# A mixture-of-experts stage on one core: another order of its tiles, one part of the weight split moved between engines, an earlier step in the first tile, and shared last additions

## The chip, the core and the metric

The kernel runs on one core of a Trainium2 chip. Its engines are TensorE (PE in the profile; PEld is its loading of weights), VectorE (DVE), ScalarE (ACT), GpSimd (POOL) and SyncE (SP), which issues all DMAs of the part discussed here. The time is the device time of one execution in microseconds (us).

## The reference

The input x has 128 batches of 32 positions with 256 features. Three residual layers follow one another:

```python
x = x + cross_attention(layernorm(x), ctx)        # 257 keys per batch
x = x + retention(layernorm(x))                   # one state per position, shared by all batches
x = x + ffn(layernorm(x))

def ffn(x):                                        # per batch, not per token
    h = tanh(x.mean(axis=1) @ W1 + b1); probs = softmax(h @ W2 + b2)
    top_p, top_i = top_k(probs, 3); w = top_p / top_p.sum()
    # for each batch b and each of its 3 experts e of 8:
    #   out[b] += w[b, e] * (gelu(x[b] @ Wa[e]) @ Wb[e])      Wa: 256 x 1024, Wb: 1024 x 256
```

All is float32. The third layer is 128 x 3 = 384 jobs of one batch (32 columns) and one expert each.

## The kernel before

The first third of the time goes to the two attention layers and the router. What the change touches is the expert stage, from about 331 us on, and the last stage after it.

**Tiles.** The jobs are sorted by expert and packed into 36 tiles: B tiles of 16 jobs (512 columns), M tiles of 8 (256 columns), S tiles of 4 (128 columns). There are 19 B, 9 M and 8 S, in the order of the string `ORDER`: S, then six times BBS, then seven B, nine M and one S. Which expert and which batches a tile has is known on the chip only; each engine loads the batch numbers of a tile into registers (`registers`, line 1056) before it copies or adds by them.

**Precision.** An S tile is multiplied in float32 with its own weights buffers. B and M tiles ("wide") are multiplied with three products of split numbers: a high part (rounded to fp32r) and a low part (the rest). So weights, inputs and hidden values of a wide tile are split first: the high part by ScalarE (`hi_part`, `high_x`, the first GELU of `gelu_wide`), the low part as a subtraction, by VectorE for inputs and hidden values (`low_x`, line 1198, and `h_lo`, line 1219), and for the weights by GpSimd and VectorE (`lo_part`, line 1045). The weights of a tile come in four parts: 0 and 1 are halves of Wa, 2 and 3 halves of Wb; each low part is an instruction on 128x1024 elements. They are loaded in the order `PARTS = (0, 2, 1, 3)`, and a part of the next tile is loaded into the one raw buffer only when the low part of the tile before is made.

**TensorE's order.** For a tile t it runs `up(t, 0)`, `down(t-1, 6)`, `up(t, 1)`, `down(t-1, 7)`, `up(t, 2)`, `down(t, 0)`, `up(t, 3)`, `down(t, 1)` and so on; where wide and S tiles meet, the last two downs of the tile before follow `up(t, 1)` together. `up` is line 1256 (wide) or 1265 (S), `down` is line 1283 or 1290. `down(t, fc)` of a wide tile waits for `h_lo` of the same fc; `up(t, 0)` of an S tile waits for its gathered columns (`own_ready`).

**The other engines, per wide tile t, while TensorE multiplies it.** They prepare the wide tile after it (called w+1) as well:

- ScalarE: for each fc the two GELU passes (lines 1154, 1155); after fc 2 the high part of the inputs, after fc 3 to 6 the high parts of weight parts 0, 2, 1, 3 (line 1127).
- VectorE: first the register loads for the tile before; for each fc `h_lo`; in fc 2 to 5 the weighted additions of the tile before (`combine`, line 1183); after fc 4 `low_x`; after fc 7 the low part of weight part 3.
- GpSimd: the low parts of weight parts 0, 2, 1 of w+1; then, if the next tile is an S, the gather of its columns (`gather_own`, line 1064, output cols_s); then the gather of the columns of the wide tile w+2 (output cols).

```python
            if w + 1 < len(WIDE):
                set_free(pool, w + 1)
                for k in PARTS[0:3]:
                    lo_part(pool, w + 1, k)
            if t + 1 < TILES and not is_wide(t + 1):
                gather_own(t + 1)
```

**The first tile** is an S. ScalarE makes the high part of the inputs of tile 1 (`high_x(0)`) before any GELU of tile 0. The weights of the additions (`slot_weights`, line 804 on TensorE, and `copy_weights`, line 840 on ScalarE) are made during tile 1. Two DMAs of 2 MB (`seed`, line 732, output acc) are issued between the weights of tile 1 and those of tile 2; the first additions wait for them.

**The last stage** (`finish`) turns the sum back into rows with 64 transposes on TensorE, VectorE adds them in 16 instructions of 128x512 (line 1346), and eight stores of 512 KB follow, each after two additions.

Of the kernel before, what the change touches and what calls it, by code (L numbers as in the profile page):

```python
# [5 lines left out]
F32 = mybir.dt.float32  # L6
I32 = mybir.dt.int32
F32R = mybir.dt.float32r
ALU = mybir.AluOpType
ACT = mybir.ActivationFunctionType  # L10
# [3 lines left out]
P = 128  # L14
B, T, D = 128, 32, 256
KEYS = 257
DC = D // P
# [12 lines left out]

KINDS = "BMS"
SIZE = dict(B=16, M=8, S=4)
ORDER = "S" + "BBS" * 6 + "B" * 7 + "M" * 9 + "S"
NUM = {k: ORDER.count(k) for k in KINDS}
BASE = dict(B=0, M=NUM["B"] * SIZE["B"], S=NUM["B"] * SIZE["B"] + NUM["M"] * SIZE["M"])
NSLOT = sum(NUM[k] * SIZE[k] for k in KINDS)
# [21 lines left out]
PAD = SIZE["S"] * T  # L58
# [7 lines left out]
def wait_for(eng, sem, count):  # L66

    if isinstance(count, int) and count <= 0:
        return
    eng.wait_ge(sem, count)  # L70
# [10 lines left out]
def turn(pe, out, rows, identity):  # L81

    return pe.transpose(out, rows, identity)  # L83
# [897 lines left out]
def experts(nc, new, m, psum, wa, wb, x3_out, route):  # L981
# [10 lines left out]
    for i in range(2):  # L992
# [19 lines left out]
    cols_ready, cols_rest, own_ready, x_hi, x_lo, added, up_done, gelu_done, h_lo, down_done = (  # L1012
        sem("e_" + n) for n in ("cols_ready", "cols_rest", "own_ready", "x_hi", "x_lo", "added", "up_done", "gelu_done",
                                "h_lo", "down_done"))
    m.added = added

    size = lambda t: SIZE[ORDER[t]]
    is_wide = lambda t: ORDER[t] != "S"
# [7 lines left out]
    def part_of(k, a, b):  # L1026

        return a[:, :, k * FF // 2:(k + 1) * FF // 2] if k < 2 else b[:, (k - 2) * FC // 2:(k - 1) * FC // 2, :]
# [9 lines left out]
        q = w % 2  # L1038
        copy(part_of(k, wa_s[q][0], wb_s[q][0]), part_of(k, raw_a, raw_b)).then_inc(w_hi[k], 1)

    def lo_part(eng, w, k):

        eng.wait_ge(w_hi[k], w + 1)
        q = w % 2
        eng.tensor_tensor(part_of(k, wa_s[q][1], wb_s[q][1]), part_of(k, raw_a, raw_b),  # L1045
                          part_of(k, wa_s[q][0], wb_s[q][0]).bitcast(F32), ALU.subtract).then_inc(w_lo[k], 1)

    def plan_of(eng, t):

# [46 lines left out]
    def on_pool(pool):  # L1096
        POOL = mybir.EngineType.Pool

        def gather_own(t):
            if own_of(t) > 0:  # L1100
                before = [u for u in range(t) if not is_wide(u)][-1]
                pool.wait_ge(up_done, ups(before, FC - 1))
            gather(pool, POOL, t, cols_s, 0, SIZE["S"]).then_inc(own_ready, 1)

        def gather_wide(w, count):
            wait_for(pool, x_hi, w)
            wait_for(pool, x_lo, w)
            gather(pool, POOL, WIDE[w], cols, 0, count).then_inc(cols_ready, 1)

        pool.wait_ge(m.xn_copied, m.xn_copies)  # L1110
        gather_own(0)
        gather_wide(0, SIZE["B"] // 2)
        for k in (2, 3):
            lo_part(pool, 0, k)
        gather_wide(1, SIZE["B"])
        for w, t in enumerate(WIDE):
            if w + 1 < len(WIDE):
                set_free(pool, w + 1)
                for k in PARTS[0:3]:
                    lo_part(pool, w + 1, k)  # L1120
            if t + 1 < TILES and not is_wide(t + 1):
                gather_own(t + 1)
            if w + 2 < len(WIDE):
                gather_wide(w + 2, size(WIDE[w + 2]))

    def on_act(act):
        copy = lambda o, i: act.activation(o, i, ACT.Copy)  # L1127

        def high_x(w):
            n, q = size(WIDE[w]) * T, w % 2  # L1130
            act.wait_ge(cols_ready, w + 1)
            if w == 0:
                act.wait_ge(cols_rest, 1)
            set_free(act, w)
            copy(x_s[q][0][:, :, 0:n], cols[:, :, 0:n]).then_inc(x_hi, 1)

        def high_w(w, k):
            set_free(act, w)
            hi_part(act, w, k, copy)

        def gelu_own(t, fc):
            act.wait_ge(up_done, ups(t, fc))
            if fc >= 4:
                act.wait_ge(down_done, downs(t, fc - 4))
            elif t > 0:
                act.wait_ge(down_done, downs(t - 1, fc + 4))
            act.activation(own_h[fc % 4][:, :], psH[fc % 4][:, 0:NS], ACT.Gelu_apprx_tanh).then_inc(gelu_done, 1)

        def gelu_wide(t, fc):
            n = size(t) * T  # L1150
            hidden = psH[fc % 4][:, 0:n]
            act.wait_ge(up_done, ups(t, fc))
            act.wait_ge(down_done, downs(t, fc - 4) if fc >= 4 else downs(t - 1, fc + 4))
            act.activation(h_s[fc % 4][0][:, 0:n], hidden, ACT.Gelu_apprx_tanh).then_inc(gelu_done, 1)  # L1154
            act.activation(hidden, hidden, ACT.Gelu_apprx_tanh).then_inc(gelu_done, 1)  # L1155

        high_x(0)
        for fc in range(FC):
            gelu_own(0, fc)
            if fc >= 4:  # L1160
                high_w(0, PARTS[fc - 4])
        route.parts["copy_weights"](act)
        for t in range(1, TILES):
            if not is_wide(t):
                for fc in range(FC):
                    gelu_own(t, fc)
                continue
            w = wide_of(t) + 1
            for fc in range(FC):
                gelu_wide(t, fc)  # L1170
                if w < len(WIDE) and fc == 2:
                    high_x(w)
                if w < len(WIDE) and 3 <= fc < 7:
                    high_w(w, PARTS[fc - 3])

    def on_dve(dve):
        DVE = mybir.EngineType.DVE
# [29 lines left out]
        for t in range(1, TILES + 1):  # L1207
            n = size(t - 1)
            v = registers(dve, DVE, t - 1, 0, n)
            if t == TILES or not is_wide(t):  # L1210
                begin_combine(t - 1)
                for piece in range(PIECES):
                    combine(t - 1, v, piece)
                continue
            w = wide_of(t) + 1
            for fc in range(FC):
                hi, lo = (h[:, 0:size(t) * T] for h in h_s[fc % 4])
                dve.wait_ge(gelu_done, gelus(t, fc))
                dve.tensor_tensor(lo, psH[fc % 4][:, 0:size(t) * T], hi.bitcast(F32), ALU.subtract).then_inc(h_lo, 1)  # L1219
                if fc == 2:  # L1220
                    begin_combine(t - 1)
                if 2 <= fc < 2 + PIECES:
                    combine(t - 1, v, fc - 2)
                if fc == 4 and w < len(WIDE):
                    low_x(w)
                if fc == 7 and w < len(WIDE):
                    lo_part(dve, w, PARTS[3])

    def on_pe(pe):
        def bank_free(t, fc):  # L1230
# [63 lines left out]
        for t in range(TILES):  # L1294
            other = t > 0 and is_wide(t) != is_wide(t - 1)
            for fc in range(FC):
                up(t, fc)
                if t > 0 and fc < 2 and not other:
                    down(t - 1, FC - 2 + fc)
                if t > 0 and fc == 1 and other:  # L1300
                    down(t - 1, FC - 2)
                    down(t - 1, FC - 1)
                    if t == 1:
                        route.parts["slot_weights"](pe)
                if fc >= 2:
                    down(t, fc - 2)
        for fc in (FC - 2, FC - 1):
# [5 lines left out]
def finish(nc, new, m, psum, out_v):  # L1313

    sem = new.sem
    G, BUF = 4, 4
    STEPS = NG // G
    X3_STORES = 8
    turned, summed = (sem("f_" + n) for n in ("turned", "summed"))
    x3_of = lambda i: m.x3_back_rows[:, i * G * D:(i + 1) * G * D]  # L1320

    def on_pool(pool):
        pass

    def on_act(act):
        pass

    def on_pe(pe):
        pe.wait_ge(m.added, PIECES * TILES)
        for i in range(STEPS):  # L1330
            for h in range(2):
                wait_for(pe, summed, 2 * (i - BUF) + h + 1)
                for g in range(2):
                    for dc in range(DC):
                        o, c = g * D + dc * P, PAD + (i * G + 2 * h + g) * P
                        last = turn(pe, psum[2 * (i % BUF) + h][:, o:o + P], m.acc[:, dc, c:c + P], m.ident[:, :])
                last.then_inc(turned, 1)

    def on_dve(dve):
        for i in range(STEPS):  # L1340
            if i % 2 == 0:
                dve.wait_ge(m.x3_back[i // 2], 16)
            for h in range(2):
                dve.wait_ge(turned, 2 * i + h + 1)
                x3 = x3_of(i)[:, 2 * h * D:2 * (h + 1) * D]
                dve.tensor_tensor(x3, psum[2 * (i % BUF) + h][:, :], x3, ALU.add).then_inc(summed, 1)  # L1346

    def on_sp(sp):
        for i in range(STEPS):
            sp.wait_ge(summed, 2 * i + 2)  # L1350
            sp.dma_start(out_v[:, i * G:(i + 1) * G, :], x3_of(i).rearrange("p (g d) -> p g d", d=D)) \
                .then_inc(m.x3_stored, 16)
        sp.wait_ge(m.x3_stored, 16 * (X3_STORES + STEPS))

    return Stage(on_pool, on_sp, on_pe, on_act, on_dve)

class Room:
# [8 lines left out]
    def sem(self, name):  # L1368
        return self.sems.enter_context(self.nc.semaphore(name))
# [93 lines left out]
```

## Time and profile before

| | us |
|---|---|
| median of 3 runs | 944.15 (943.17 to 944.69) |
| the profiled execution's own time | 943.0 |
| its span, first to last instruction | 941.1 |
| TensorE busy | 872.7 (93%) |
| VectorE, ScalarE, GpSimd busy | 531.3, 537.6, 398.6 |

The span is 1.9 us shorter than the time of the same execution, which is 1.15 us below the median. In the rows below, a timeline row gives the start from the beginning of the span, the length, engine, line, operation, output and inputs, shape and count; a bracket at its end gives the idle time of the engine before it and what ended it. Matmuls overlap, so that their rate is read from start to start.

### The profile page before, as it was taken

The numbers are of one execution on the slowest core, as the hardware profiler recorded it, in microseconds if no ns is written. First come the engines' busy times: TensorE is split into PE (matmuls) and PEld (weight loads), VectorE is DVE, ScalarE is ACT, GpSimd is POOL, SyncE is SP. The second block draws the span as 40 slices with busy tenths as digits, with TensorE's granted clock in tenths as the row PEclk, the third lists the DMA queues.
The fourth block names the chain that finished last, engine by engine and source line by source line (L and its number), as shares of the span: only waits on it lengthen the run. The fifth ranks groups of instructions, "written<-read, shape, count | busy, mean of one in ns | idle before, by whom it ended". The sixth has DMA issues, their size and how long they took to land.

```text
span 941.1 us, 20456 instructions
## 1 busy us (share of the span) xinstructions
PE 872.7 (93%) x5882; PEld 732.2 (78%) x5882; DVE 531.3 (56%) x1367; ACT 537.6 (57%) x1063; POOL 398.6 (42%) x710
## 2 busy tenths in 40 slices
PE   6799999999973589999999999999999999999995
PEld 4577778777842378888888888888888888899995
DVE  2466666666649734536354545444466655677755
ACT  4365656666624646465656556464666666677750
POOL 3122222222217345454543535252555554578840
PEclk9999999999985779999999999999999999999999
DMA  8844454444203196252534243432223333355595
GB/s 286 266 153 151 151 152 153 149 158 162 83 1 134 57 394 221 91 179 91 171 99 146 102 135 112 136 107 74 89 90 107 100 109 102 124 179 162 160 296 192
DMA packets 97977, 137.01 MB, mean 146 GB/s; under 512 B 4066, under 2 KB 62562, under 8 KB 97634
## 3 DMA queue, kind: packets, MB, share of 16 engines
q1 hardware_dynamic: 97890, 136.00, 44.5%
q8 instruction: 36, 0.59, 0.3%
q14 instruction: 51, 0.42, 0.1%
HBM read 123.41 MB, written 8.39 MB: 140 GB/s over the span
## 4 chain that ended last, share of the span: by engine, by line
PE 63%; DVE 4%; issue 2%; ACT 0%; DVEq 0%; ACTq 0%
PE pair L1283 28%; PE pair L1256 27%; PE pair L1290 3%; PE pair L1265 3%; DVE x_rows L1346 1%; DVE bn L861 1%; DVE ret_q L852 1%; PE pair L83 1%; PE pair L749 0%; DVE pool_w L873 0%; DVEq L1056 0%; PE pair L741 0%; ACT ret_q L812 0%; DVE bn L865 0%; DVE x_all L856 0%
## 5 line engine op out<-in xcount | busy, mean ns | idle before, releaser
L1219 DVE TENSOR_TENSOR h_lo<-pair,h_hi 128x512 fp32r<-128x512 f32 (+1 forms) x224 | 132.2, 601 | 230.3 <-ACT pair L1155 226.4
L1045 POOL TENSOR_TENSOR wa_lo<-raw_a,wa_hi 128x1024 fp32r<-128x1024 f32 x54 | 136.9, 2535 | 211.1 <-ACT wa_hi L1127 211.1
L1154 ACT ACTIVATE h_hi<-pair 128x512 fp32r<-128x512 f32 (+1 forms) x224 | 118.6, 529 | 165.4 <-PE pair L1256 164.5
L1283 PE MATMUL pair<-h_hi,wb_hi 128*128 128x512 f32 (+1 forms) x448 | 160.4, 358 | 8.7 <-issue 8.7
L1256 PE MATMUL pair<-x_hi,wa_hi 128*128 128x512 f32 (+1 forms) x448 | 160.2, 357 | 0.0
L1256 PE MATMUL pair<-x_lo,wa_hi 128*128 128x512 f32 (+1 forms) x448 | 159.1, 355 | 0.0
L1283 PE MATMUL pair<-h_lo,wb_hi 128*128 128x512 f32 (+1 forms) x448 | 159.1, 355 | 0.0
L1256 PE MATMUL pair<-x_hi,wa_lo 128*128 128x512 f32 (+1 forms) x448 | 159.0, 355 | 0.0
L1283 PE MATMUL pair<-h_hi,wb_lo 128*128 128x512 f32 (+1 forms) x448 | 159.0, 355 | 0.0
L1155 ACT ACTIVATE pair<-pair 128x512 f32<-128x512 f32 (+1 forms) x224 | 118.0, 527 | 0.0
L1183 DVE SCALAR_TENSOR_TENSOR acc<-pair,slot_w,acc 128x64 f32 x408 | 90.6, 275 | 33.9 <-PE pair L1290 27.2
L1064 POOL COPY cols<-xnT 128x64 f32 x368 | 82.1, 276 | 48.5 <-issue 48.5
L1283 PEld LDWEIGHTS pair<-h_hi,wb_hi 128*128 128x128 f32 x448 | 84.7, 189 | 22.5 <-issue 10.6
L1256 PEld LDWEIGHTS pair<-x_hi,wa_lo 128*128 128x128 f32 x448 | 84.7, 189 | 12.0
L1283 PEld LDWEIGHTS pair<-h_hi,wb_lo 128*128 128x128 f32 x448 | 84.6, 189 | 11.9
L1256 PEld LDWEIGHTS pair<-x_lo,wa_hi 128*128 128x128 f32 x448 | 84.7, 189 | 11.5
L1256 PEld LDWEIGHTS pair<-x_hi,wa_hi 128*128 128x128 f32 x448 | 84.7, 189 | 11.5
L1283 PEld LDWEIGHTS pair<-h_lo,wb_hi 128*128 128x128 f32 x448 | 84.7, 189 | 11.4
L1045 POOL TENSOR_TENSOR wb_lo<-raw_b,wb_hi 128x1024 fp32r<-128x1024 f32 x29 | 80.5, 2779 | 14.1 <-ACT wb_hi L1127 14.1
L237 POOL TENSOR_SCALAR var_eps_b<-bn2b 128x1 f32<-128x1 f32 x32 | 7.1, 223 | 172.2 <-issue 87.6
L83 PE MATMUL pair<-ident,acc 128*128 128x128 f32 x576 | 74.2, 274 | 3.7 <-DVE acc L1183 1.7
L411 ACT ACTIVATE xnT<-pair 128x512 f32<-128x512 f32 x96 | 53.9, 597 | 29.2 <-PE pair L83 29.2
(203 smaller groups left out, 1388.6 us busy)
## 6 DMA issues: line engine op xcount, KB each, us to landing
acc<-in_ctx_dram SPq DMA_DIRECT2D x32, 1024.0 KB
raw_a<-in_L_ffn_Wa_dram SPq DMA_DIRECT2D x56, 512.0 KB, 3.6
raw_b<-in_L_ffn_Wb_dram SPq DMA_DIRECT2D x56, 512.0 KB, 3.9
own_a<-in_L_ffn_Wa_dram SPq DMA_DIRECT2D x16, 512.0 KB, 5.7
own_b<-in_L_ffn_Wb_dram SPq DMA_DIRECT2D x16, 512.0 KB, 6.6
x_all<-in_x_dram SPq DMA_DIRECT2D x8, 512.0 KB, 7.0
xnT<-in_ctx_dram SPq DMA_DIRECT2D x32, 128.0 KB
out_dram<-x_all SPq DMA_DIRECT2D x8, 512.0 KB, 3.0
```

Source lines behind the costliest of these rows:

```text
L83: return pe.transpose(out, rows, identity)
L411: copy = lambda o, i: act.activation(o, i, ACT.Copy)
L1045: eng.tensor_tensor(part_of(k, wa_s[q][1], wb_s[q][1]), part_of(k, raw_a, raw_b), part_of(k, wa_s[q][0], wb_s[q][0]).bitcast(F32), ALU.sub ...
L1064: last = eng.tensor_copy(dst[:, :, (first + j) * T:(first + j + 1) * T], m.xnT[:, :, ds(v[j], T)])
L1154: act.activation(h_s[fc % 4][0][:, 0:n], hidden, ACT.Gelu_apprx_tanh).then_inc(gelu_done, 1)
L1155: act.activation(hidden, hidden, ACT.Gelu_apprx_tanh).then_inc(gelu_done, 1)
L1183: last = dve.scalar_tensor_tensor(out=m.acc[:, :, ds(v[j], T)], in0=psZ_both[t % 2][:, :, j * T:(j + 1) * T], scalar=m.slot_w[:, slot_of(t ...
L1219: dve.tensor_tensor(lo, psH[fc % 4][:, 0:size(t) * T], hi.bitcast(F32), ALU.subtract).then_inc(h_lo, 1)
L1256: last = pe.matmul(out, wa_s[q][a][:, dc, fc * P:(fc + 1) * P], x_s[q][b][:, dc, 0:n], start=(k == 0), stop=(k == DC * len(TERMS) - 1))
L1265: last = pe.matmul(out, own_a[:, dc, fc * P:(fc + 1) * P], cols_s[:, dc, :], start=(dc == 0), stop=(dc == DC - 1))
L1283: last = pe.matmul(psZ[r][dc][:, 0:n], wb_s[q][a][:, fc, dc * P:(dc + 1) * P], h_s[fc % 4][b][:, 0:n], start=(fc == 0 and k == 0), stop=(f ...
L1290: last = pe.matmul(psZ[r][dc][:, 0:n], own_b[:, fc, dc * P:(dc + 1) * P], own_h[fc % 4][:, :], start=(fc == 0), stop=(fc == FC - 1))
```

## The change

The counts of B, M and S tiles stay; the order becomes S, BBMBBMB, then seven times BMBS. So every M tile now stands between two B tiles, and each S tile after the first follows a B.

Weight part 2 instead of part 3 has its low part made by VectorE, in two instructions of 128x512 after fc 6 and fc 7; GpSimd makes parts 0, 1, 3. ScalarE's copies in a tile become part 0 after fc 2, the inputs after fc 3, parts 2, 1, 3 after fc 4, 5, 6. In the first tile `high_x(0)` comes after the GELU of fc 2, `copy_weights` after that of fc 3, and `slot_weights` on TensorE ahead of the first down. In the last stage 4 of the 16 additions are made by ScalarE (copy out of PSUM) and GpSimd (addition).

```diff
-ORDER = "S" + "BBS" * 6 + "B" * 7 + "M" * 9 + "S"
+ORDER = "S" + "BBMBBMB" + "BMBS" * 7
...
-    def lo_part(eng, w, k):
+    def lo_part(eng, w, k, half=None):
 
         eng.wait_ge(w_hi[k], w + 1)
         q = w % 2
-        eng.tensor_tensor(part_of(k, wa_s[q][1], wb_s[q][1]), part_of(k, raw_a, raw_b),
-                          part_of(k, wa_s[q][0], wb_s[q][0]).bitcast(F32), ALU.subtract).then_inc(w_lo[k], 1)
+        cut = lambda t: t if half is None else t[:, half * t.shape[1] // 2:(half + 1) * t.shape[1] // 2, :]
+        last = eng.tensor_tensor(cut(part_of(k, wa_s[q][1], wb_s[q][1])), cut(part_of(k, raw_a, raw_b)),
+                                 cut(part_of(k, wa_s[q][0], wb_s[q][0])).bitcast(F32), ALU.subtract)
+        if half != 0:
+            last.then_inc(w_lo[k], 1)
...
                 set_free(pool, w + 1)
-                for k in PARTS[0:3]:
+                for k in (0, 1, 3):
                     lo_part(pool, w + 1, k)
...
-        high_x(0)
         for fc in range(FC):
             gelu_own(0, fc)
+            if fc == 2:
+                high_x(0)
+            if fc == 3:
+                route.parts["copy_weights"](act)
             if fc >= 4:
                 high_w(0, PARTS[fc - 4])
-        route.parts["copy_weights"](act)
...
-                if w < len(WIDE) and fc == 2:
+                if w < len(WIDE) and fc == 3:
                     high_x(w)
-                if w < len(WIDE) and 3 <= fc < 7:
-                    high_w(w, PARTS[fc - 3])
+                if w < len(WIDE) and fc in (2, 4, 5, 6):
+                    high_w(w, PARTS[(2, 4, 5, 6).index(fc)])
...
-                if fc == 7 and w < len(WIDE):
-                    lo_part(dve, w, PARTS[3])
+                if fc >= 6 and w < len(WIDE):
+                    lo_part(dve, w, 2, fc - 6)
...
-                    if t == 1:
-                        route.parts["slot_weights"](pe)
+                if t == 0 and fc == 2:
+                    route.parts["slot_weights"](pe)
                 if fc >= 2:
                     down(t, fc - 2)
...
+    BY_TWO = [k for k in range(2 * STEPS) if k % 4 == 2]
...
     def on_dve(dve):
+        for k in range(2 * STEPS):
+            if k not in BY_TWO:
+                dve.wait_ge(m.x3_back[k // 4], 16)
+                dve.wait_ge(turned, k + 1)
+                dve.tensor_tensor(x3_of(k), bank(k), x3_of(k), ALU.add).then_inc(summed, 1)
+
+    def on_act(act):
+        for n, k in enumerate(BY_TWO):
+            act.wait_ge(turned, k + 1)
+            wait_for(act, summed_too, n - 1)
+            act.activation(held(n), bank(k), ACT.Copy).then_inc(copied, 1)
+
+    def on_pool(pool):
+        for n, k in enumerate(BY_TWO):
+            pool.wait_ge(m.x3_back[k // 4], 16)
+            pool.wait_ge(copied, n + 1)
+            pool.tensor_tensor(x3_of(k), held(n), x3_of(k), ALU.add).then_inc(summed_too, 1)
```

## Rows read from the trace of the kernel before

**Rows 1.** Page, part 1: busy time of each engine, share of the span, instructions

```profile
PE 872.7 (93%) x5882; PEld 732.2 (78%) x5882; DVE 531.3 (56%) x1367; ACT 537.6 (57%) x1063; POOL 398.6 (42%) x710
```

**Rows 2.** Waits of TensorE, 400 us to the end: total, times, longest

```profile
PE pair L1283 <- issue: 7.7, 9, 1.0
```

**Rows 3.** Timeline of TensorE at two starts of an M tile (start, length)

```profile
805.52 0.35 PE L1283 MATMUL pair<-h_hi,wb_hi 128*128 128x256 f32 x1 [0.99 <-issue]
...
854.60 0.28 PE L1256 MATMUL pair<-x_lo,wa_hi 128*128 128x256 f32 x1
854.72 0.28 PE L1256 MATMUL pair<-x_hi,wa_lo 128*128 128x256 f32 x1
855.85 0.36 PE L1283 MATMUL pair<-h_hi,wb_hi 128*128 128x256 f32 x1 [0.85 <-issue]
```

**Rows 4.** Timeline of VectorE, from the last B tile to the first M

```profile
799.42 0.69 DVE L1219 TENSOR_TENSOR h_lo<-pair,h_hi 128x512 fp32r<-128x512 f32 x1 [2.03 <-ACT pair L1155]
800.03 1.22 DVE L1045 TENSOR_TENSOR wb_lo<-raw_b,wb_hi 128x1024 fp32r<-128x1024 f32 x1
805.00 1.09 DVE L1219 TENSOR_TENSOR h_lo<-pair,h_hi 128x256 fp32r<-128x256 f32 x3 [3.75 <-ACT h_hi L1154]
```

**Rows 5.** Timeline of GpSimd, then VectorE, from one M tile to the next

```profile
851.90 2.43 POOL L1045 TENSOR_TENSOR wa_lo<-raw_a,wa_hi 128x1024 fp32r<-128x1024 f32 x1
854.25 2.50 POOL L1064 COPY cols<-xnT 128x64 f32 x8
...
852.05 3.36 DVE L1045 TENSOR_TENSOR wb_lo<-raw_b,wb_hi 128x1024 fp32r<-128x1024 f32 x1
```

**Rows 6.** Timelines of the first two tiles: TensorE, ScalarE, VectorE

```profile
335.36 1.22 PE L1290 MATMUL pair<-own_h,own_b 128*128 128x128 f32 x4 [1.50 <-ACT own_h L1147]
...
345.79 1.36 PE L804 MATMUL pair<-hot,wide 128*128 128x408 f32 x6
346.99 0.40 PE L1256 MATMUL pair<-x_hi,wa_hi 128*128 128x512 f32 x1
349.50 0.47 PE L1283 MATMUL pair<-h_hi,wb_hi 128*128 128x512 f32 x1 [0.97 <-issue]
...
357.79 0.39 PE L1283 MATMUL pair<-h_hi,wb_hi 128*128 128x512 f32 x1
...
334.09 1.06 ACT L1127 ACTIVATE x_hi<-cols 128x1024 fp32r<-128x1024 f32 x1 [9.59 <-DVE cols L1064]
...
351.92 0.28 DVE L1183 SCALAR_TENSOR_TENSOR acc<-pair,slot_w,acc 128x64 f32 x1 [0.51 <-DMA acc<-xnT]
```

**Rows 7.** Timelines of ScalarE, GpSimd, VectorE, TensorE where an S tile begins

```profile
484.91 1.05 ACT L1127 ACTIVATE wb_hi<-raw_b 128x1024 fp32r<-128x1024 f32 x1
...
483.31 3.04 POOL L1045 TENSOR_TENSOR wa_lo<-raw_a,wa_hi 128x1024 fp32r<-128x1024 f32 x1 [0.31 <-ACT wa_hi L1127]
486.29 0.78 POOL L1064 COPY cols_s<-xnT 128x64 f32 x4
...
487.74 0.69 DVE L1219 TENSOR_TENSOR h_lo<-pair,h_hi 128x512 fp32r<-128x512 f32 x1 [1.70 <-ACT pair L1155]
...
487.79 1.05 PE L1265 MATMUL pair<-cols_s,own_a 128*128 128x128 f32 x8
```

**Rows 8.** Last stage: stores issued; stretches with TensorE clock, DMA share, GB/s

```profile
926.70 9.47 SPq L1351 DMA_DIRECT2D out_dram<-x_rows  x8
...
928.00:940.00 12.00, 3.82 (x36) 3.59 (x33) 7.04 (x12) 0.00 (x0) 0.00 (x0) 0.86 1.03 339
```

**Rows 9.** Stretches by busy time of engines and granted clock (PEclk)

```profile
18.40:21.80 3.40, 2.09 (x16) 1.67 (x17) 0.99 (x3) 1.42 (x4) 0.00 (x0) 1.00 0.76 265
34.00:38.30 4.30, 0.04 (x5) 0.01 (x1) 0.55 (x2) 0.60 (x1) 0.04 (x1) 1.00 0.94 328
38.90:42.20 3.30, 3.30 (x15) 2.68 (x14) 1.48 (x5) 1.68 (x5) 0.00 (x0) 0.50 0.86 247
331.00:339.20 8.20, 6.70 (x30) 6.41 (x31) 2.24 (x9) 1.86 (x6) 0.94 (x6) 0.50 1.07 371
```

More of the change, by code:

```diff
@@ L1014, in experts @@
                                 "h_lo", "down_done"))
-    m.added = added
+    m.added, m.cols = added, cols
     size = lambda t: SIZE[ORDER[t]]
@@ L1318, in finish @@
     X3_STORES = 8
[L1319 to L1326, printed above, removed]
+    turned, summed, copied, summed_too = (sem("f_" + n) for n in ("turned", "summed", "copied", "summed_too"))
+    x3_of = lambda k: m.x3_back_rows[:, k * 2 * D:(k + 1) * 2 * D]
+    bank = lambda k: psum[k % (2 * BUF)][:, :]
+    BY_TWO = [k for k in range(2 * STEPS) if k % 4 == 2]
@@ L1328, in on_pe, with freed @@
+    by_two = lambda k: sum(u < k for u in BY_TWO)
+    held = lambda n: m.cols[:, n % 2, :]
+    def freed(pe, k):
+        if k >= 0:
+            if k in BY_TWO:
+                pe.wait_ge(copied, by_two(k + 1))
+            else:
+                pe.wait_ge(summed, k + 1 - by_two(k + 1))
     def on_pe(pe):
         pe.wait_ge(m.added, PIECES * TILES)
[L1330 to L1337, printed above, removed]
@@ L1339, in on_dve @@
-    def on_dve(dve):
[L1340 to L1346, printed above, removed]
+        for k in range(2 * STEPS):
+            freed(pe, k - 2 * BUF)
+            for g in range(2):
+                for dc in range(DC):
+                    o, c = g * D + dc * P, PAD + (2 * k + g) * P
+                    last = turn(pe, bank(k)[:, o:o + P], m.acc[:, dc, c:c + P], m.ident[:, :])
+            last.then_inc(turned, 1)
@@ new lines, in on_dve @@
+    def on_dve(dve):
+        for k in range(2 * STEPS):
+            if k not in BY_TWO:
[7 more added lines that the diff above has]
+            act.activation(held(n), bank(k), ACT.Copy).then_inc(copied, 1)
@@ L1348, in on_sp @@
+    def on_pool(pool):
[3 more added lines that the diff above has]
+            pool.tensor_tensor(x3_of(k), held(n), x3_of(k), ALU.add).then_inc(summed_too, 1)
     def on_sp(sp):
         for i in range(STEPS):
-            sp.wait_ge(summed, 2 * i + 2)
-            sp.dma_start(out_v[:, i * G:(i + 1) * G, :], x3_of(i).rearrange("p (g d) -> p g d", d=D)) \
+            sp.wait_ge(summed, 2 * i + 2 - by_two(2 * i + 2))
+            wait_for(sp, summed_too, by_two(2 * i + 2))
+            sp.dma_start(out_v[:, i * G:(i + 1) * G, :],
+                         m.x3_back_rows[:, i * G * D:(i + 1) * G * D].rearrange("p (g d) -> p g d", d=D)) \
```

## The prediction

> **What bounds the kernel now.** I read the page first: TensorE is busy for 93% of the span [rows 1], so a change gains only where TensorE stands still or loses where it is made to. The second view is therefore its waits in the expert stage. From 400 us on there is one kind: nine waits of together 7.7 us, each ahead of a down [rows 2]. The timeline puts them at the starts of the nine M tiles, at `down(t, 0)`: 0.99 us at the first M, 0.85 at the others [rows 3]. Start to start the loss is a little more, since the pipeline has to fill again: 855.85 - 854.72 less the usual 0.12 (854.72 - 854.60) is 1.01, so 0.16 above the idle time, and 1.15 at the first. Together 1.15 + 8 x 1.01 = 9.2 us. That is all that the mixed order could win; at the S tiles TensorE does not wait today.
>
> The third view is what ended these waits; there are two causes. At the first M, VectorE began `h_lo` of the B tile's fc 7 at 799.42, made the low part in 1.22 us, then stood idle for 3.75 us and began the M tile's first `h_lo` at 805.00 [rows 4]. In between lie only the 16 register loads for the B tile before; GELU was done long ago. From M to M it is another thing: VectorE's low part took 3.36 us instead of 1.22, because GpSimd's low part ran until 851.90 + 2.43 = 854.33; VectorE then went ahead, and GpSimd's gather, whose first copy was due at 854.25, stood behind it [rows 5]. There the register loads (8) are hidden behind the 3.36.
>
> **From B to M.** The new order has nine such borders, today it has one. Each has the 16 register loads of a B tile behind the same `h_lo` of fc 7. That VectorE's last low part is a half does not shorten this: the loads are the sequencer's and run beside a low part (from M to M no idle time follows it). So 9 x 1.15 = 10.35 us against 9.2 today: +1.15. Lower bound: if the loads begin only when the low part ends, each border is shorter by 1.22 - 0.69 (a half has the shape of `h_lo` with 512 columns, 0.69 [rows 4]), 0.53 us: 5.6 us in all, -3.6. I take +1.1, since from M to M the loads are hidden [rows 5].
>
> **From M to B.** Today, M to M, GpSimd's third low part ends at 854.33 and the down is due at 854.84. In the new order this part follows the copy after fc 6 instead of fc 5: one step of TensorE, 12 matmuls of 0.12 or 1.44 us, and VectorE's first half ahead of it 0.69, so 2.1 later. But an M tile after a B is itself longer by the two downs of the B: a 512-column matmul takes 0.23 ((357.79 - 349.50) / 36 [rows 6]), so 12 x 0.11 = 1.3. Counted from the next tile's start the part ends 0.8 later, at 855.1; the second half 0.69, `h_lo` 0.69: 856.5. The down is due later too, by three ups of a B, 18 x 0.11 = 2.0: 856.8. So nothing, by 0.3 us. If the 1.3 did not help, each border would cost 1.0, nine of them 9. I take 0.
>
> **From B to S, the largest term.** Today GpSimd's third low part is part 1, whose high part ScalarE makes after fc 5. It ends at 486.35, the four copies of the S tile's columns run from 486.29 to 487.07, and TensorE begins the S tile at 487.79: 0.7 us to spare [rows 7]. After the change the third is part 3. Its high part is the copy after fc 6, which ends at 484.91 + 1.05 = 485.96, and `gather_own` is queued behind this low part on GpSimd, though it needs nothing of it. TensorE in turn has `up` of the S tile first in its queue, and it waits for the gather. Step by step: VectorE's first half holds the port from the end of GpSimd's second low part (about 483.3 + 2.4 = 485.7) to 486.4; the third low part runs 0.35 late, 486.3 to 488.75; the second half stands ready since the end of `h_lo` of fc 7 (487.74 + 0.69 = 488.43) and goes first, to 489.3; the gather's first copy ends with it, the other three take 0.55 more: 489.85. TensorE stands for 489.85 - 487.79 = 2.1 us, with the downs of the B tile queued behind. There are six such places: tiles 11, 15, ... 31; the last S follows the last wide tile, after which no low part is made. 6 x 2.1 = +12.6. Bounds: without any push by the halves 485.96 + 2.43 + 0.78 = 489.17, 1.4 each, 8.4; with both halves in full 1.38 more, 2.8 each, 16.6.
>
> Who goes first at 488.75 decides between 2.1 and 1.7 a place. VectorE, waiting since 852.05, went ahead of the gather from M to M [rows 5]; so I take 12.6. The Trainium skill (SBUF — State Buffer, section "Who interferes with whom") says that a VectorE instruction with two SBUF inputs and a GpSimd instruction that reads SBUF exclude each other for a whole instruction, and that issue order decides who blocks. By that the half, issued before the low part ends, also goes first, 12.6; were the gather first it would be 10.4. The trace agrees: 3.36 against 1.22.
>
> **Last stage.** The adds become faster, but the stores do not: from 928 to 940 the DMA engines are 1.03 busy at 339 GB/s [rows 8]. The stream begins with the first store at 926.70, whose two adds stay on VectorE. The second store waits for ScalarE's copy (half of the 1.05 that twice the columns take [rows 7]) and half a low part's time on GpSimd (1.2), an estimated 0.3 us later than today, while the first is still under way. So 0; if the stream had a gap, 0.3 lost; if the stores were not the bound, the last add would come about 1.7 sooner.
>
> **First tile.** Three things change [rows 6]. The first down waited 1.50 us because ScalarE made x_hi (334.09 to 335.15) before the first GELU; this goes. Into the gap come the six slot matmuls, 1.2 us at full clock (346.99 - 345.79); but the clock is at half (1.2 GHz) until 339.2 [rows 9], so 2.4, which overruns the gap by about 0.5, half of it lost. In tile 1 the 1.2 us go, and with `copy_weights` out of ScalarE's way the 0.97 before its first down (1.13 with the refill). Sum: 1.2 + 1.13 - 0.25 = 2.1 won. What is late next: ScalarE now wants raw part 0 of tile 2 already after fc 2. That load stands behind the seed, which landed at 351.9, and takes 1.3 us at about 400 GB/s: 353.2. Copy 1.05, the two GELU passes of fc 3 about 1.1 (an estimate, as long as a copy of twice the columns), `h_lo` 0.69: 356.1, while its down is due at 357.79 - 2.1 = 355.7. 0.4 goes back, and about 0.3 more where the late fc 7 pushes the register loads of tile 2. Net -1.4; bounds 0 and -2.1.
>
> **Sum.** 943.0 (span 941.1 and 1.9 around it) + 12.6 + 1.1 + 0 + 0 - 1.4 = 955.3. That execution lies 1.15 under the median, so 956.5 beside the median of 944.15: slower by 1.3%.
>
> **Rivals.** (a) The clock falls behind the S waits. TensorE idle for 4.3 us was followed by a stretch at half clock (38.9 to 42.2), while 3.40 - 2.09 = 1.3 us without work near 20 us left the clock at full [rows 9]. 2.1 lies between. A stretch of 3.3 us at 1.2 GHz loses 1.65: behind all six 966, behind half 961.5. The Trainium skill (TensorE: Matmul & The Clock Gate, Part 1) has the throttled clock as the default that activity lifts, so falls are possible here; no run shows them for 2 us.
>
> (b) Not slower: the gather comes in time. If ScalarE's copy of part 3 or GpSimd ran 2.1 us ahead of the row of the copy [rows 7], TensorE would not stand at the S tiles, and 956.5 - 12.6 = 943.9 would be left; with the first tile at its better bound 943.2, with the B to M borders at theirs 939. It turns the sign from a wait under 0.05 us per S tile. Against it: ScalarE's copies stand in the order of TensorE's fc and cannot run ahead.
>
> (c) The M borders go away as the change of order would have it: 956.5 - 10.35 = 946.1, still slower by 0.2%. Against it: the first M is the very border [rows 4].
>
> (d) M to B costs what M to M costs today, 1.0: 965.5.
>
> **Chances.** The forecast 0.62, its own range 952 to 961; (a) 0.17; (b) 0.11; (c) 0.04; (d) 0.06. What a measurement here can tell from no change is about 0.2%, 1.9 us. Of (b) 0.08 lies within that and 0.03 below; (c), at the edge, counts as slower. Faster 0.03, same 0.08, slower 0.89. The range 948 to 966 takes in (a) and (d) and the bounds of the S term, and leaves out (b) and (c), 0.15.
>
> **What would show it.** TensorE's waits after 400 us: six of about 2 us ahead of line 1265, released by GpSimd's cols_s, and nine of about 1 us ahead of line 1283 at M tiles, none where a B follows an M. GpSimd's cols_s copies after the start of the S tile instead of 0.7 before. The first down of tile 0 without a wait. DMA busy throughout the last 12 us. The prediction is wrong if cols_s is ready in time, if the M waits vanish with 16 register loads before them, or if the clock is below 1.00 between 400 and 920.

## The result, and the profile after

The changed kernel took 965.27 us (median of 5 runs, 964.46 to 966.93) against 944.15 us: 2.3% slower, ratio 1.0226 (95% interval 1.0206 to 1.0246). The forecast was slower, 956.5 us in a range of 948 to 966: the direction and most of the mechanism, but 21.1 us were lost where 12.4 were forecast. The profiled execution took 964.65 us with a span of 962.6, so 21.5 more than the span before.

The page, as in [rows 1]:

```profile
PE 882.2 (92%) x5882; PEld 737.3 (77%) x5882; DVE 512.4 (53%) x1390; ACT 539.3 (56%) x1067; POOL 381.7 (40%) x714
```

TensorE's share fell by one point, and its busy time grew by 9.5 us though the count of matmuls is the same, 5882. Matmuls at half clock count as busy for longer: the mean granted clock of the span went from 0.970 to 0.964, an estimated 7 us of the 9.5. The share of busy time hides that. The waits of TensorE from 325 us on (total, times, longest; line 1270 is up of an S tile, 1288 down of a wide one, 83 the transposes of the last stage) are the counterpart of [rows 2]:

```profile
PE pair L1270 <- issue: 11.3, 6, 1.9
PE pair L1288 <- issue: 9.3, 9, 1.3
...
PE pair L83 <- DVE acc L1188: 2.6, 1, 2.6
PE pair L1288 <- DVE h_lo L1224: 2.2, 1, 2.2
```

Before there was one kind of wait in the expert stage after 400 us, 7.7 us in all. Now there are six waits of 1.9 us at S tiles, which the kernel before does not have, and the nine at M tiles have grown to 9.3. The label "issue" says only that the profile names no engine; the timelines show which one it was.

**Where an S tile begins.** Timelines of ScalarE, GpSimd, VectorE and TensorE around the start of tile 11, the counterpart of [rows 7]:

```profile
531.09 1.05 ACT L1130 ACTIVATE wb_hi<-raw_b 128x1024 fp32r<-128x1024 f32 x1
...
532.22 2.52 POOL L1046 TENSOR_TENSOR wb_lo<-raw_b,wb_hi 128x1024 fp32r<-128x1024 f32 x1 [0.31 <-ACT wb_hi L1130]
534.68 1.23 POOL L1067 COPY cols_s<-xnT 128x64 f32 x4
...
531.81 0.68 DVE L1046 TENSOR_TENSOR wb_lo<-raw_b,wb_hi 128x512 fp32r<-128x512 f32 x1
533.92 0.69 DVE L1224 TENSOR_TENSOR h_lo<-pair,h_hi 128x512 fp32r<-128x512 f32 x1 [1.43 <-ACT pair L1158]
534.53 0.75 DVE L1046 TENSOR_TENSOR wb_lo<-raw_b,wb_hi 128x512 fp32r<-128x512 f32 x1
...
533.74 0.39 PE L1288 MATMUL pair<-h_hi,wb_lo 128*128 128x512 f32 x1
536.01 1.13 PE L1270 MATMUL pair<-cols_s,own_a 128*128 128x128 f32 x8 [1.88 <-issue]
```

ScalarE's last copy ends at 532.14, GpSimd's third low part (here wb_lo, part 3) runs from 532.22 to 534.74, and the four copies of cols_s are behind it, until 535.91. TensorE's last matmul ahead of the wait starts at 533.74, its next, up of the S tile, at 536.01 (the last two downs of the B tile come behind it): 2.27 us from start to start instead of 0.23, so 2.04 lost. VectorE's first half (531.81) made the low part only 0.1 us longer (2.52 instead of 2.41); its second half (534.53, 0.75) held the first copy of the gather. All six waits are alike to 0.01 us.

**The clock.** Busy time of the engines and, third from the end, the granted clock in stretches behind the S waits at 536.0, 601.7 and 668.9:

```profile
536.10:539.40 3.30, 3.30 (x19) 2.88 (x20) 0.00 (x0) 0.56 (x2) 1.48 (x8) 1.00 0.85 259
602.40:605.70 3.30, 3.30 (x11) 2.72 (x10) 0.00 (x0) 0.56 (x2) 1.40 (x8) 0.50 0.88 312
606.00:609.00 3.00, 3.00 (x25) 2.80 (x24) 1.58 (x8) 0.56 (x2) 0.00 (x0) 1.00 0.40 128
669.00:672.30 3.30, 3.30 (x19) 2.88 (x20) 0.00 (x0) 0.56 (x2) 1.49 (x8) 1.00 0.83 245
```

Behind the waits at 536.0 and 668.9 the clock stayed at full, behind the one at 601.7 it was at half (1.2 GHz) for a stretch of 3.4 us. So it went behind three of the six equal waits, those at 601.7, 734.6 and 867.6. These S tiles took 10.58 us, the others 9.00, so 1.58 each, 4.7 us in all.

**Where an M tile begins.** VectorE and TensorE at the start of tile 13, the counterpart of [rows 3] and [rows 4]:

```profile
565.01 0.69 DVE L1224 TENSOR_TENSOR h_lo<-pair,h_hi 128x512 fp32r<-128x512 f32 x1 [1.43 <-ACT pair L1158]
565.62 0.77 DVE L1046 TENSOR_TENSOR wb_lo<-raw_b,wb_hi 128x512 fp32r<-128x512 f32 x1
570.59 1.09 DVE L1224 TENSOR_TENSOR h_lo<-pair,h_hi 128x256 fp32r<-128x256 f32 x3 [4.20 <-ACT h_hi L1157]
...
569.84 0.28 PE L1261 MATMUL pair<-x_hi,wa_lo 128*128 128x256 f32 x1
571.12 0.36 PE L1288 MATMUL pair<-h_hi,wb_hi 128*128 128x256 f32 x1 [1.00 <-issue]
...
L1059 DVEq FUSED_REGOPS  x16: 183/183/190, 566.2 to 570.3; - x16
L1059 DVEq TENSOR_LOAD <-plan x1: 1101/1101/1101, 565.0 to 565.0; - x1
```

The first `h_lo` of the M tile starts 5.58 us after the last of the B tile, exactly as in [rows 4], though the low part between them is now 0.77 us long and not 1.22; the idle time grew to 4.20 by the same amount. TensorE loses 1.15 (571.12 - 569.84 less 0.12). The last two rows are VectorE's sequencer at line 1059 (`registers`) between 564 and 572 us (count, shortest, median and longest in ns, first and last start): a load of 1.10 us that begins with the `h_lo` of the B tile, then sixteen register operations, one every 0.28 us, until 570.5. The load runs beside the `h_lo` and the half, the operations long outlast the half, which is over at 566.39, and the next `h_lo` starts right behind them.

**Where a B tile follows an M.** VectorE's two halves at the start of tile 14:

```profile
578.70 1.82 DVE L1046 TENSOR_TENSOR wb_lo<-raw_b,wb_hi 128x512 fp32r<-128x512 f32 x1
...
580.77 2.55 DVE L1046 TENSOR_TENSOR wb_lo<-raw_b,wb_hi 128x512 fp32r<-128x512 f32 x1
```

Here both halves stand behind GpSimd's second and third low parts (577.55 to 579.96 and 579.91 to 582.78) and take 1.82 and 2.55 us instead of 0.68. TensorE does not wait for them: the first down of the B tile comes only after three of its ups and the last two downs of the M tile, at 584.68, and its `h_lo` is ready at 583.92.

**The first two tiles.** TensorE, ScalarE and VectorE at the down of fc 3 in tile 1 (compare 357.79 in [rows 6]), and the clock behind it:

```profile
353.79 0.39 PE L1261 MATMUL pair<-x_hi,wa_lo 128*128 128x512 f32 x1
356.33 0.57 PE L1288 MATMUL pair<-h_hi,wb_hi 128*128 128x512 f32 x1 [2.16 <-DVE h_lo L1224]
...
353.53 1.06 ACT L1130 ACTIVATE wa_hi<-raw_a 128x1024 fp32r<-128x1024 f32 x1 [6.38 <-DMA raw_a<-in_L_ffn_Wa_dram]
354.49 0.58 ACT L1157 ACTIVATE h_hi<-pair 128x512 fp32r<-128x512 f32 x1
...
352.22 0.28 DVE L1188 SCALAR_TENSOR_TENSOR acc<-pair,slot_w,acc 128x64 f32 x1 [4.35 <-DMA acc<-xnT]
355.59 0.69 DVE L1224 TENSOR_TENSOR h_lo<-pair,h_hi 128x512 fp32r<-128x512 f32 x1 [3.09 <-ACT pair L1158]
...
356.70:360.00 3.30, 3.30 (x9) 2.60 (x8) 2.47 (x4) 3.30 (x6) 0.32 (x1) 0.50 0.47 142
```

TensorE got there at 354.0, not 357.8, and waited 2.16 us: ScalarE stood from 347 to 353.53 for raw part 0 of tile 2, with the GELU of fc 3 queued behind the copy. Then the clock was at half for 3.4 us. Tile 2 began at 364.90 instead of 364.59: 0.3 us later, not earlier.

**The end.** VectorE's last additions, the first transposes, the stores, and a stretch with the clock, the counterpart of [rows 8]:

```profile
938.87 0.28 DVE L1188 SCALAR_TENSOR_TENSOR acc<-pair,slot_w,acc 128x64 f32 x1 [5.05 <-PE pair L1295]
939.34 3.64 DVE L1188 SCALAR_TENSOR_TENSOR acc<-pair,slot_w,acc 128x64 f32 x15 [0.19 <-issue]
944.18 1.54 DVE L1188 SCALAR_TENSOR_TENSOR acc<-pair,slot_w,acc 128x64 f32 x4 [1.20 <-PE pair L1295]
...
945.77 3.50 PE L83 MATMUL pair<-ident,acc 128*128 128x128 f32 x21 [2.57 <-DVE acc L1188]
...
947.85 9.80 SPq L1372 DMA_DIRECT2D out_dram<-x_rows  x8
...
949.00:950.00 1.00, 1.00 (x7) 1.00 (x6) 0.70 (x2) 0.00 (x0) 0.41 (x1) 0.50 1.03 349
```

The B tile before the last S now has sixteen additions (938.87 to 942.98) where an M had eight, and the register loads of the last tile follow them; so its four additions begin 1.0 us after TensorE's end (943.2), and TensorE waits 2.57 instead of 1.73. From the last down to the end of the span it is 19.4 us, before it was 18.3. The clock fell behind this wait as well, to half from 947.1 to 950.5, in the midst of the transposes. The first store is 0.84 us later after the last down than before, so that much of the 1.2 goes to the wait and some 0.3 to the rest of the stage at the lower clock; in experiment 1, with the same wait and no fall there, the end takes 19.1.

The sum of these, in spans: S waits 12.2, clock behind them 4.7, M starts 1.6 more than before (nine of 1.15 to 1.50 against 9.2), first tiles 0.3, end 1.2: 20.0 of 21.5 us. The rest is in small differences of the tiles' lengths, 0.1 us at each S tile among them.

### The profile page after: what moved, and what is told of

Its sections match the earlier page's. It is cut to its first block, busy times and chain, and to the rows that moved or that the text cites. A ratio compares the mean times of both kernels' runs of the same rounds, so it can differ in the third digit from the quotient of the medians.

```text
span 962.6 us, 20508 instructions
## 1 busy us (share of the span) xinstructions
PE 882.2 (92%) x5882; PEld 737.3 (77%) x5882; DVE 512.4 (53%) x1390; ACT 539.3 (56%) x1067; POOL 381.7 (40%) x714
## 4 chain that ended last, share of the span: by engine, by line
PE 60%; DVE 4%; issue 3%; DMA 2%; ACT 1%; DVEq 0%; POOLq 0%; SPq 0%; ACTq 0%
PE pair L1288 26%; PE pair L1261 26%; PE pair L1270 3%; PE pair L1295 2%; PE pair L83 1%; DMA raw_a<-in_L_ffn_Wa_dram 1%; DVE bn L861 1%; DVE ret_q L852 1%; DVE h_lo L1224 1%; ACT pair L1158 0%; DMA own_a<-in_L_ffn_Wa_dram 0%; DVE acc L1188 0%; PE pair L749 0%; DVE pool_w L873 0%; PE pair L741 0%
## 5 line engine op out<-in xcount | busy, mean ns | idle before, releaser
L1046 POOL TENSOR_TENSOR wa_lo<-raw_a,wa_hi 128x1024 fp32r<-128x1024 f32 x54 | 130.0, 2407 | 249.3 <-ACT wa_hi L1130 249.2
L1288 PE MATMUL pair<-h_hi,wb_hi 128*128 128x512 f32 (+1 forms) x448 | 163.0, 364 | 11.4 <-issue 9.3
L1288 PE MATMUL pair<-h_lo,wb_hi 128*128 128x512 f32 (+1 forms) x448 | 161.5, 361 | 0.0
L1288 PE MATMUL pair<-h_hi,wb_lo 128*128 128x512 f32 (+1 forms) x448 | 161.1, 359 | 0.0
L1288 PEld LDWEIGHTS pair<-h_hi,wb_lo 128*128 128x128 f32 x448 | 86.0, 192 | 12.6
L1261 PEld LDWEIGHTS pair<-x_hi,wa_lo 128*128 128x128 f32 x448 | 84.7, 189 | 12.2
L1067 POOL COPY cols<-xnT 128x64 f32 x368 | 67.9, 240 | 43.0 <-issue 42.8
L1046 POOL TENSOR_TENSOR wb_lo<-raw_b,wb_hi 128x1024 fp32r<-128x1024 f32 x29 | 76.3, 2632 | 14.3 <-ACT wb_hi L1130 14.3
L83 PEld LDWEIGHTS pair<-ident,acc 128*128 128x128 f32 x576 | 66.8, 144 | 5.6 <-DVE acc L1188 2.8
```

What stands on the lines that cost most here:

```text
L1046: last = eng.tensor_tensor(cut(part_of(k, wa_s[q][1], wb_s[q][1])), cut(part_of(k, raw_a, raw_b)), cut(part_of(k, wa_s[q][0], wb_s[q][0])) ...
L1067: last = eng.tensor_copy(dst[:, :, (first + j) * T:(first + j + 1) * T], m.xnT[:, :, ds(v[j], T)])
L1261: last = pe.matmul(out, wa_s[q][a][:, dc, fc * P:(fc + 1) * P], x_s[q][b][:, dc, 0:n], start=(k == 0), stop=(k == DC * len(TERMS) - 1))
L1288: last = pe.matmul(psZ[r][dc][:, 0:n], wb_s[q][a][:, fc, dc * P:(dc + 1) * P], h_s[fc % 4][b][:, 0:n], start=(fc == 0 and k == 0), stop=(f ...
```

## The experiments

Each was timed beside the kernel before on the same chip, in three rounds.

**1. The gather ahead of the third low part.** The changed kernel with this edit:

```diff
-                for k in (0, 1, 3):
+                for k in (0, 1):
                     lo_part(pool, w + 1, k)
             if t + 1 < TILES and not is_wide(t + 1):
                 gather_own(t + 1)
+            if w + 1 < len(WIDE):
+                lo_part(pool, w + 1, 3)
```

> The changed kernel with one edit: GpSimd gathers the columns of a following S tile after its second low part, ahead of the third. Queue theory (the six waits of 2.04 us at S tiles come from the gather queued behind the third low part, and three falls of the clock, 1.6 us each, come from these waits): both go, 12.2 + 4.8 us, so 965.3 - 17.0 = 948.3 us, no wait ahead of line 1270 and the clock at 1.00 from 370 to 940. Rival (the mixed order itself, its weight traffic or the halved low part cost the time): 965 us, with waits elsewhere.

Measured 946.89 us, ratio to before 1.0027 (1.001 to 1.0044). TensorE's waits (line 1290 is down of a wide tile here):

```profile
PE pair L1290 <- issue: 9.3, 9, 1.3
...
PE pair L83 <- DVE acc L1190: 2.6, 1, 2.6
PE pair L1290 <- DVE h_lo L1226: 2.1, 1, 2.1
```

The waits ahead of up of an S tile are gone, and the only stretch at half clock after 340 us and before the last stage is the one behind the first tiles' wait (2.1 us here too). Two instructions in another order on one engine are worth 18 us: this shows that the S waits, and the falls of the clock behind them, come from the queue on GpSimd.

**2. The new order alone** on the kernel before (the first line of the diff):

```diff
-ORDER = "S" + "BBS" * 6 + "B" * 7 + "M" * 9 + "S"
+ORDER = "S" + "BBMBBMB" + "BMBS" * 7
```

> The kernel before with the new order of tiles and nothing else. Queue theory: no wait at S tiles, since the third low part on GpSimd is still part 1; nine M starts of 1.15 instead of 9.2 us in all (+1.2), the interleaving of B and M about +1.1, sixteen additions instead of eight before the last S tile's (+0.8): 944.2 + 3.1 = 947.3 us. Rival (the order costs the time): 958 us or more.

Measured 949.70 us, ratio 1.0054 (1.0028 to 1.008), 2.4 above what was expected, and far from the rival; against its own before (943.59) the order costs 6.1 us. TensorE's waits at line 1283, which hold the nine M starts and the one of tile 1:

```profile
PE pair L1283 <- issue: 10.6, 10, 1.3
```

Of the nine, two took 1.34 idle instead of 1.0. No wait at S tiles from 400 us on. The clock was at half for 3.4 us at 931, in the transposes, behind the 2.6 us that TensorE waits there with this order; that part was not in the expectation.

**3. The other division of the weight split alone**, on the kernel before, old order: `lo_part` with halves, parts 0, 1, 3 on GpSimd, ScalarE's copies as in the diff.

```diff
-                for k in PARTS[0:3]:
+                for k in (0, 1, 3):
...
-                if fc == 7 and w < len(WIDE):
-                    lo_part(dve, w, PARTS[3])
+                if fc >= 6 and w < len(WIDE):
+                    lo_part(dve, w, 2, fc - 6)
```

> The kernel before with the other division of the weight split alone (parts 0, 1, 3 on GpSimd, part 2 in halves on VectorE, ScalarE's copies after fc 2 to 6 in the new order), old order of tiles. Queue theory: six waits of about 2.0 us at S tiles (12.2), the clock falling behind some of them (0 to 9.6), and M to M up to 0.7 more each, since the second half waits for a later third low part (0 to 5.6): 958 to 971, most likely 963 us. Rival (the order is to blame): 944 us, no wait at S tiles.

Measured 969.03 us, ratio 1.0254 (1.0209 to 1.03); inside the expected bounds, 6 above the likeliest value. TensorE's waits (line 1268 up of an S tile, 1286 down of a wide one):

```profile
PE pair L1268 <- issue: 11.3, 6, 1.9
PE pair L1286 <- DVE h_lo L1222: 10.0, 11, 1.1
...
PE pair L1286 <- issue: 2.0, 2, 1.0
```

The same six waits of 1.9 us at S tiles, in the old order. The clock fell behind five of them instead of three, and the M tiles wait 11.0 us (one of the two waits in the last row, 1.0, is in tile 1) where before it was 7.7. So the larger part of the loss sits in the division, 25.4 us against the 6.1 of the order alone; the new order has no borders from M to M, where the division costs 3.3 more.

**4. The register loads earlier.** The changed kernel, where the registers of a B tile are loaded within that tile:

```diff
-            v = registers(dve, DVE, t - 1, 0, n)
+            v = early or registers(dve, DVE, t - 1, 0, n)
+            early = []
...
                     lo_part(dve, w, 2, fc - 6)
+                if fc in (5, 6) and size(t) == SIZE["B"]:
+                    early = early + list(registers(dve, DVE, t, (fc - 5) * 8, 8))
```

> The changed kernel with one edit: for a B tile VectorE's 16 register loads stand in the B tile itself, eight after fc 5 and eight after fc 6, instead of at the start of the next tile. Register theory: the nine waits of 1.15 to 1.5 us at M tiles go, 10.7 us, and the last S tile's additions come 0.8 sooner: 965.3 - 11.5 = 953.8 us. Rival (VectorE's half or GpSimd's low part holds the first h_lo of an M tile): the M waits stay, 964 to 965 us.

Measured 952.62 us, 12.7 less than the changed kernel (ratio to before 1.0082, 1.005 to 1.0114). TensorE's waits (line 1274 up of an S tile, 1292 down of a wide one, 83 the last stage):

```profile
PE pair L1274 <- issue: 9.1, 4, 2.3
PE pair L1274 <- DVE h_lo L1226: 4.0, 2, 2.3
...
PE pair L1292 <- DVE h_lo L1226: 2.2, 1, 2.2
PE pair L83 <- DVE acc L1188: 1.7, 1, 1.7
```

Not one of the nine M waits is left (the 2.2 at line 1292 is the first tiles' one), and the wait in the last stage is 1.7 again instead of 2.6. Neither the low part nor GpSimd held the M tiles: the 16 register loads did. The S waits stay and are longer, 2.3 us at five places and 1.7 at one, 13.1 in all against 11.3: the loads after fc 5 hold the `h_lo` of fc 6 and with it VectorE's first half, which now begins at the same time as GpSimd's third low part (529.15 and 529.16 ahead of tile 11); that part then takes 2.91 us instead of 2.52. At the place with 1.7 it takes 2.38. The clock fell behind two of them, one fewer than in the changed kernel, which gives back 1.6.

**5. The last stage alone** on the kernel before (the diff of `finish`).

> The kernel before with the shared additions of the last stage alone. Store theory (the DMA engines are busy from the first store to the end, and the first store is not earlier): no change, 944.2 us within 0.4. Rival (the additions set the end): 1.5 us less, 942.6.

Measured 943.90 us, ratio 1.0003 (0.9987 to 1.0019). The shared additions are worth nothing by themselves, as is to be expected where the stores set the end [rows 8].

**6. The first tile alone** on the kernel before (the diff's edits of `high_x(0)`, `copy_weights` and `slot_weights`).

> The kernel before with the reordered first tile alone. Theory (TensorE reaches the down of fc 3 in tile 1 some 3 us earlier and stands there, since ScalarE's copies for tile 2 wait for columns and weights that come at 353 us and stand ahead of the GELU of fc 3; a wait of 2 us may bring the clock down): 943.5 to 944.5 us, a wait of about 2 us near 354 to 356. Rival (the first tile gains what its own waits were): 940.5 us.

Measured 943.46 us, ratio 0.9994 (0.9979 to 1.0009). TensorE's waits at line 1285, and ScalarE's first copy for tile 2:

```profile
PE pair L1285 <- issue: 7.7, 9, 1.0
...
PE pair L1285 <- DVE h_lo L1221: 2.4, 1, 2.4
...
353.90 1.06 ACT L1127 ACTIVATE x_hi<-cols 128x1024 fp32r<-128x1024 f32 x1 [6.66 <-POOL cols L1064]
```

Its own waits go and one of 2.4 us comes, at 356.71, followed by half clock to 360.1. The order of ScalarE's copies in tile 1 is the old one here, so it is not the earlier copy of part 0 alone that holds the GELU of fc 3. Here the copy of the inputs stands ahead of it and waits until 353.90 for GpSimd's columns; in the changed kernel it was part 0, until 353.53 for its load.

**7. The first tile, and in tile 1 the copies for tile 2 later.** Experiment 6 with

```diff
-                if w < len(WIDE) and fc == 2:
+                if w < len(WIDE) and fc == (4 if t == 1 else 2):
                     high_x(w)
-                if w < len(WIDE) and 3 <= fc < 7:
-                    high_w(w, PARTS[fc - 3])
+                if w < len(WIDE) and (4 if t == 1 else 3) <= fc < (8 if t == 1 else 7):
+                    high_w(w, PARTS[fc - (4 if t == 1 else 3)])
```

> The kernel before with the reordered first tile, and in tile 1 alone ScalarE's five copies for tile 2 after fc 4 to 7 instead of fc 2 to 6. Theory: the GELU of fc 3 no longer stands behind them, the wait near 356 us goes and with it the fall of the clock: 3.7 us less than before, 940.5 us. Rival (what stands at 356 us is VectorE behind the seed): as with the first tile alone, 943.5 to 944.5.

Measured 941.28 us, ratio 0.9972 (0.9956 to 0.9988). TensorE's waits at line 1285:

```profile
PE pair L1285 <- issue: 8.4, 10, 1.0
```

The wait at 356 and the half clock behind it are gone; the tenth short wait, 0.7 us near 369, is at the start of tile 2. Tile 2 began 29.8 us after tile 0; before it was 33.6. This shows that the late GELU, not VectorE behind the seed, held TensorE.

**8. All four low parts on GpSimd in M tiles.** Experiment 7, and

```diff
                 for k in PARTS[0:3]:
                     lo_part(pool, w + 1, k)
+            late = w + 1 < len(WIDE) and ORDER[t] == "M"
...
                 gather_wide(w + 2, size(WIDE[w + 2]))
+            if late:
+                lo_part(pool, w + 1, PARTS[3])
...
-                if fc == 7 and w < len(WIDE):
+                if fc == 7 and w < len(WIDE) and ORDER[t] != "M":
                     lo_part(dve, w, PARTS[3])
```

> The kernel of the later copies, old order, and in M tiles GpSimd makes all four low parts (the fourth after its gather), so that VectorE has none there. Port theory (from M to M the first h_lo waits for a low part of 3.36 us that stands behind GpSimd's): the eight waits of 1.0 us go, 940.5 - 8.0 = 932.5 us, if GpSimd (four parts of 2.4 us and a gather of 1.5 us) keeps up with a tile of 11.6 us; if it does not, 936. Rival (the register loads hold the first h_lo there too): 940 us.

Measured 936.46 us, ratio 0.9921 (0.9904 to 0.9938): 4.8 less than experiment 7, not 8. TensorE's waits at line 1288:

```profile
PE pair L1288 <- issue: 3.1, 6, 1.0
```

The first of them, 0.7, is the one at tile 2, the second the border from B to M, 1.0. From M to M the tiles went from 12.6 to 11.9 and 12.0, so most of the 1.0 is gone; 0.3 to 0.5 from start to start stays at seven of the eight and 0.7 at the last, and what holds it was not followed up.

**9. The three waits of the changed kernel mended together**: the edits of 1 and 4, and ScalarE's copies in tile 1 after fc 4 to 7.

> The changed kernel, its order kept, with three edits: the gather ahead of the third low part, the 16 register loads inside the B tile, and in tile 1 ScalarE's copies for tile 2 after fc 4 to 7. If the three waits explain the loss, what they cost adds up: of 965.3 us the S waits and the clock behind them take 17, the register loads 11.5, the first tile about 3, so 934 us, faster than before by 1%. If the order or the split have a cost of their own beyond these waits, 940 us or more.

Measured 930.89 us, ratio to before 0.9853 (0.9837 to 0.987): the fastest kernel of all, 3 below the expectation. All of TensorE's waits from 325 us on:

```profile
PE pair L791 <- DVE hot_first L952: 3.8, 1, 3.8
PE pair L1278 <- DMA own_a<-in_L_ffn_Wa_dram: 3.6, 1, 3.6
PE pair L83 <- DVE acc L1192: 1.7, 1, 1.7
```

In the expert stage nothing is left but the wait for the first weights (the first row is the router). An M tile lasts 12.83 us instead of 14.05, an S tile 8.90, the clock is at full from 338.7 to 925.7, and from the last down to the end it is 18.3 us. Beyond the waits, this run shows no cost of the new order.

**10. Experiment 8 with the registers of a B tile loaded within it**, as in 4.

> The old order with the first tile mended, all four low parts on GpSimd in M tiles, and now the 16 register loads inside the B tile too. Theory: the 1.15 us at the one border from B to M and the 0.9 us at the start of tile 2 go: 936.5 - 2.0 = 934.5 us. If the loads inside the tile hold VectorE's h_lo in B tiles: 936.5 or more.

Measured 933.61 us, ratio 0.9881 (0.9864 to 0.9897), 2.9 less than experiment 8. So the old order gains by the same edit, but stays 2.7 us behind experiment 9. Its M to M starts still wait, 0.1 to 0.3 us idle each and 0.9 at the last; what else separates the two kernels was not taken apart.

## Why the prediction came out as it did

**S tiles: held.** 2.1 us at each of six places were forecast, 2.04 were measured, and experiment 1 takes them away. In the detail, the first half did not push the third low part by 0.35 (it ran from 531.81 to 532.49, the low part began at 532.22 and took 2.52 instead of 2.41), and the second half held the gather, as worked out from [rows 5].

**B to M: held.** 1.15 each, by the register loads, which experiment 4 shows; the 0.53 of the lower bound did not come. One of the nine took 1.50, so 1.6 more than before in place of 1.1.

**M to B: held.** No wait at a B tile behind an M. The third low part ends 3.7 us after the start of the B tile where 3.9 was worked out, and the spare time is 0.8 us instead of 0.3.

**The clock: wrong.** By the prediction's own sign, a clock below 1.00 between 400 and 920, this part failed. The step "2.1 lies between", which left the falls behind the S waits to rival (a) with 0.17, is where the largest part of the miss lies: 4.7 us, three of six, which is the rival's case of half. 4.3 us and 1.3 us of idle time were the rows at hand, and the forecast took the side of the shorter. The Trainium skill (TensorE: Matmul & The Clock Gate, Part 1) has the throttled clock as the default that activity lifts. The trace agrees: 1.88 us without work inside a busy stretch took the clock down in three of six equal cases here and in five of six in experiment 3, and it was at full again while the matmuls went on. What decides between equal waits is not shown by any run.

**First tile: wrong.** Forecast -1.4, measured +0.3. The point before which TensorE cannot go on was found in the right place (356.1 forecast, 356.33 measured), but TensorE came to it earlier than worked out, since the clock was at full from 336.1 and not 339.2; it then stood for 2.16 us instead of 0.4. The longer wait alone moves nothing behind that point; but the clock fell once more, which takes 1.5 (eight matmuls, 356.71 to 360.08, of 0.42 us from start to start instead of 0.23). The step had no place for a fall of the clock behind the wait that it foresaw itself.

**Last stage: wrong by 1.2.** That the shared additions gain nothing held (experiment 5). What the prediction did not price is the order's effect there: sixteen additions of a B tile and its 16 register loads ahead of the last S tile's, and a fall of the clock behind the longer wait. With the registers early (experiments 4 and 9) the 1.2 are gone.

**In sum** 0.1 (S starts 0.4 below the forecast, M starts 0.5 above) + 4.7 (clock at S) + 1.7 (first tile) + 1.2 (end) of the 8.7 us that the forecast of 12.4 was short; about 1.0 is in the lengths of tiles and in the noise of single executions. The range held the time, near its upper end, because it took in rival (a), and that is in part luck: only 4.7 of the 8.7 us are that rival's, and with five falls, as in experiment 3, the time would have been about 968.

## What to carry to other kernels

On an engine that works through its queue in order, look at what stands behind an instruction that is moved to a later release: here one low part was moved one copy later, and a gather of 0.8 us behind it, which needed nothing of it, held TensorE for 2 us. Price a wait of TensorE of about 2 us with a possible fall of its clock, 1.6 us more in about half of the cases here. When a wait is taken away, work out what the engine runs into next with the time that it has gained, and put work that waits for late data behind what is needed sooner.

## What the runs showed of the hardware

Waits of the same length, 1.88 us idle, brought TensorE's clock down in three of six cases in one kernel and in five of six in another, and the six of 1.7 to 2.3 in experiment 4 in two: the length alone does not decide. Each fall lasted 3.4 us and cost 1.6.

Sixteen register loads on VectorE's sequencer put 5.58 us between the starts of two instructions, whatever the low part beside them takes (1.22 or 0.77 us): one load of 1.10 us and sixteen register operations 0.28 us apart. Moved into the middle of a B tile they leave no wait at the M tiles; in experiment 4 the waits at the S tiles grew by 0.4 us at five of six places, and in experiment 9, where no gather stands behind the low part, none is left.

A half of a low part takes 0.68 us on VectorE against 1.22 for the whole, and 1.82 and 2.55 where it stands behind a low part on GpSimd, from M to B. On GpSimd the first copy of the gather takes 0.70 us behind a half, the other three 0.23 each.
